# Decoder layer on one core: normalising after the value product, four norms applied on ScalarE, a new group order

**Profile.** How to read it: one execution, slowest core, us unless ns; L and a number is a source line. 1 busy time by engine, 2 the same in 40 slices (tenths; PEclk the granted TensorE clock), 3 DMA queues, 4 the chain that set the end, 5 groups by cost and what they waited for, 6 DMA issues and landing times. The chain is left out here.

```text
span 1576.8 us, 25925 instructions
## 1 busy us (share of the span) xinstructions
PE 1355.6 (86%) x6811; PEld 979.6 (62%) x6834; DVE 1253.2 (79%) x3362; ACT 712.7 (45%) x1413; POOL 768.3 (49%) x706
## 2 busy tenths in 40 slices
PE   5867999999999999999968888888888885599997
PEld 4655666666666666666646766676666664466665
DVE  5976777777777777777567999999999977699996
ACT  4654443444444444444424334333443341477775
POOL 1214555555555555555344555555555553354454
PEclk9988998999999999999959999999999998799999
DMA  3451000000000000000001101010011000000000
GB/s 106 131 151 45 1 1 1 0 0 0 0 0 0 0 0 0 0 0 1 1 16 22 21 9 22 11 17 16 12 20 17 8 9 1 0 21 20 20 20 27
DMA packets 96768, 29.48 MB, mean 19 GB/s; under 512 B 55940, under 2 KB 96300, under 8 KB 96708
## 3 DMA queue, kind: packets, MB, share of 16 engines
q1 hardware_dynamic: 96708, 28.77, 8.0%
HBM read 19.51 MB, written 4.19 MB: 15 GB/s over the span
## 5 line engine op out<-in xcount | busy, mean ns | idle before, releaser
L722 POOL TENSOR_TENSOR b_hl<-b_hf,b_hh 128x512 fp32r<-128x512 f32 (+1 forms) x176 | 225.6, 1288 | 257.1 <-ACT b_hh L915 257.1
L930 ACT ACTIVATE b_sg<-b_psG 128x512 f32<-128x512 f32 (+1 forms) x224 | 133.4, 596 | 270.9 <-PE b_psG L839 266.9
L1132 DVE TENSOR_TENSOR b_mu<-b_psU,b_sg 128x512 f32<-128x512 f32 x176 | 120.2, 689 | 145.1 <-PE b_psU L839 143.2
L915 ACT ACTIVATE b_hh<-b_hf 128x512 fp32r<-128x512 f32 (+1 forms) x224 | 139.1, 621 | 1.9 <-DVE b_hf L1119 1.9
L2310 POOL TENSOR_TENSOR d_hq<-d_hc,d_big 128x512 bf16<-128x512 f32 x64 | 82.3, 1285 | 107.3 <-DVE d_hc L2393 106.4
L1119 DVE TENSOR_TENSOR b_hf<-b_psW,b_mu 128x512 f32<-128x512 f32 x176 | 119.7, 680 | 0.0
L1781 POOL TENSOR_TENSOR c_pn<-c_pr,c_iv 128x616 f32<-128x616 f32 x64 | 81.7, 1276 | 72.4 <-DVE c_iv L1940 51.8
L216 DVE TENSOR_SCALAR c_n<-c_y,c_ln_mean,c_ln_rstd 128x128 f32<-128x128 f32 x192 | 107.4, 639 | 10.9 <-POOL c_ln_rstd L229 10.5
L964 POOL TENSOR_TENSOR b_ex<-ebase,b_dif 128x8 f32<-128x8 f32 x64 | 106.9, 1697 | 11.5 <-DVE b_dif L1027 10.5
L809 PE MATMUL b_psY<-b_hl,dh 128*128 128x512 f32 (+1 forms) x224 | 108.8, 486 | 1.1 <-DVE b_hl L722 0.7
L1682 ACT ACTIVATE c_pT<-c_psP 128x512 f32<-128x512 f32 x64 | 38.1, 595 | 141.7 <-PE c_psP L1486 141.7
(11 more groups left out here) (307 smaller groups left out, 3642.9 us busy)
## 6 DMA issues: line engine op xcount, KB each, us to landing
X<-in_x SPq DMA_DIRECT2D x16, 256.0 KB, 3.1
out_x<-X SPq DMA_DIRECT2D x16, 256.0 KB, 2.3
ctxs<-in_ctx SPq DMA_DIRECT2D x16, 154.0 KB
mski<-in_mask_BxS_if SPq DMA_DIRECT2D x16, 154.0 KB, 4.1
ctxv<-in_ctx SPq DMA_DIRECT2D x16, 154.0 KB
c_ctxs<-in_ctx SPq DMA_DIRECT2D x16, 154.0 KB
c_kbd<-c_kT SPq DMA_DIRECT2D x128, 19.2 KB, 1.9
c_vp<-c_vs SPq DMA_DIRECT2D x64, 19.2 KB
```

The lines of the kernel that those rows point to most:

```text
L722: eng.tensor_tensor(hl[0:m, q, :], hf[0:m, q, :], hh[0:m, q, :].bitcast(F32), ALU.subtract).then_inc(ready, 1)
L915: act.activation(hh[0:m, q, :], hf[0:m, q, :], ACT.Copy).then_inc(hh_ready, 1)
L930: act.activation(sg[0:m, j % 2, :], psG[j % 2][0:m, :], ACT.Silu).then_inc(sg_ready, 1)
L1132: v.tensor_tensor((hf if j < ST else mu)[0:m, q, :], psU[j % 2][0:m, :], sg[0:m, j % 2, :], ALU.mult).then_inc(mu_ready, 1)
```

**Timings so far.**

| | before |
|---|---|
| time, median of 3 runs | 1573.32 us (1572.49 to 1581.24) |
| profiled execution, span | 1576.8 us |
| TensorE (PE) busy | 1355.6 us, 86% |
| VectorE (DVE) busy | 1253.2 us, 79% |
| ScalarE (ACT) busy | 712.7 us, 45% |
| GpSimd (POOL) busy | 768.3 us, 49% |

**Computes.**

```python
def _layernorm(x, axis=-1, eps=1e-05):
    m = jnp.mean(x, axis=axis, keepdims=True)
    v = jnp.var(x, axis=axis, keepdims=True)
    return (x - m) / jnp.sqrt(v + eps)
...
        scores = jnp.where(diag[None, :, :], scores, -jnp.inf)   # self attention: diagonal alone
        attn = jax.nn.softmax(scores, axis=-1)
        sa = jnp.einsum('bnm,bmc->bnc', attn, v) @ sa_out_w.T + sa_out_b
        x = _ln(tgt + sa, ln1_g, ln1_b)
        d = Cx // H
        ...
        a = jax.nn.softmax(jnp.einsum('bhnd,bhmd->bhnm', qh, kh) / jnp.sqrt(jnp.float32(d)), axis=-1)
        ca = jnp.einsum('bhnm,bhmd->bhnd', a, vh).transpose(0, 2, 1, 3).reshape(Bx, N, Cx)
        ca = ca @ mha_out_w.T + mha_out_b
        x = _ln(x + ca, ln2_g, ln2_b)
        ff = jax.nn.relu(x @ lin1_w.T + lin1_b) @ lin2_w.T + lin2_b
        return _ln(x + ff, ln3_g, ln3_b)
...
    x = x + jnp.tanh(g_xattn[1]) * _L1_xattn_ref(_layernorm(x, axis=-1), ctx_1024, ...)
```

**Change tried.** The exponentials go to the transposes and the value product as they are. The value matrix gets eight more columns, ones in the rows of each head, so that the product also gives each head's sum of exponentials. VectorE then multiplies the product by the inverse sums, and TensorE transposes that result (before, the product came out transposed). The four norms are applied on ScalarE as scale and bias; GpSimd works out the bias. The lists of all engines are put in another order.

```diff
+        def fold_pool(pool, g, slot, tiles, sems):
+            negmean, var, vareps, rstd_t, shift_t = (t[:, slot, :] for t in tiles[4:])
...
+            pool.tensor_tensor(vareps, var, eps_tile[:, :], ALU.add).then_inc(eps, 1)
+            pool.wait_ge(eps, g + 1)
+            pool.tensor_tensor(rstd_t, vareps, half_neg[:, :], ALU.pow).then_inc(rstd, 1)
+            pool.wait_ge(rstd, g + 1)
+            pool.tensor_tensor(shift_t, negmean, rstd_t, ALU.mult).then_inc(shift, 1)
+
+        def fold_apply(act, g, slot, src, dst, tiles, sems):
+            rstd_t, shift_t = tiles[7], tiles[8]
+            act.wait_ge(sems[5], g + 1)
+            for b in range(GB):
+                i = act.activation(dst(b), src(b), ACT.Identity, bias=shift_t[:, slot, b:b + 1],
+                                   scale=rstd_t[:, slot, b:b + 1])
+            i.then_inc(sems[6], 1)
...
-            vp = sb(st, "c_vp", [P, 2, GB, NC, D])
+            DV = D + H
+            vp = sb(st, "c_vp", [P, 2, GB, NC, DV])
...
-            psO = bank(st, "c_psO")
+            psPV = bank(st, "c_psPV")
+            psO, psCT = psPV[:, 2 * P:2 * P + DV], psPV[:, 0:2 * P]
...
                     def keys(g):
-                        pe.wait_ge(y1_ready, g + 1)
+                        if later(g, 2):
+                            pe.wait_ge(y2_ready, g - 1)
+                        else:
+                            pe.wait_ge(y1_ready, g + 1)
...
                         for c in range(NC):
-                            i = pe.matmul(at(psO, b), vp[0:chunk[c], slot, b, c, :], pT[0:chunk[c], b % 2, c, :],
+                            i = pe.matmul(psO, pT[0:chunk[c], b % 2, c, :], vp[0:chunk[c], slot, b, c, :],
                                           start=(c == 0), stop=(c == NC - 1))
                         i.then_inc(pv_done, 1)
...
+                    def headsT(g, b):
+                        pe.wait_ge(cn_ready, GB * g + b + 1)
+                        pe.transpose(at(psCT, b % 2), cn[:, b % 2, :], ident[:, :]).then_inc(ct_done, 1)
...
# TensorE, group: the order after (scores(g, 0) and probsT(prv, 3) stand before it as they did)
                             lin2(pp, 0)
                         if prv is not None:
+                            headsT(prv, GB - 2)
                             pv(prv, GB - 1, other)
                         if pp is not None:
                             lin2(pp, 1)
-                        if prv is not None:
-                            out_proj(prv, other)
-                        scores(g, 1, p, slot)
-                        probsT(g, 0)
                         if nxt is not None:
                             t0(nxt)
                             ctxT(nxt, p if slot == 0 else p + 1, other)
-                        pv(g, 0, slot, p)
+                        scores(g, 1, p, slot)
+                        probsT(g, 0)
+                        if prv is not None:
+                            headsT(prv, GB - 1)
                         if nxt is not None:
                             self_attention(nxt)
                             values(nxt)
+                        pv(g, 0, slot, p)
                         scores(g, 2, p, slot)
+                        if prv is not None:
+                            out_proj(prv, other, nxt is not None)
                         probsT(g, 1)
+                        headsT(g, 0)
                         if nxt is not None:
                             keys(nxt)
+                        pv(g, 1, slot)
                         if prv is not None:
                             t2(prv)
-                        pv(g, 1, slot)
-                        if prv is not None:
-                            lin1(prv, 0)
-                            lin1(prv, 1)
                         scores(g, 3, p, slot)
                         probsT(g, 2)
                         if nxt is not None:
                             t1(nxt)
+                        headsT(g, 1)
+                        if prv is not None:
+                            lin1(prv, 0)
+                            lin1(prv, 1)
+                        if nxt is not None:
+                            q(nxt)
+                        pv(g, 2, slot)
                         if prv is not None:
                             lin1(prv, 2)
                             lin1(prv, 3)
-                        if nxt is not None:
-                            q(nxt)
-                        pv(g, 2, slot)
...
# ScalarE, group: the order after, from exps(g, 2)
+                        exps(g, 2)
+                        if nxt is not None:
                             c_k(nxt, nxt_p, other)
-                        c_probsT(g, 1)
+                            apply1(nxt, other)
+                        if prv is not None:
+                            apply2(prv, other)
+                        c_probsT(g, 2)
+                        c_ca(g, slot, 0)
                         if prv is not None:
                             c_t2(prv)
...
# GpSimd
-                        pool.tensor_tensor(pn[:, b % 2, :, :], pr[:, b % 2, :, :],
-                                           iv[:, b % 2, :].unsqueeze(2).broadcast_to([P, H, M]), ALU.mult)\
-                            .then_inc(pn_ready, 1)
...
# VectorE
-                    def softmax_b(g, b):
-                        v.wait_ge(exp_ready, GB * g + b + 1)
-                        v.tensor_reduce(sm[:, b % 2, :], pr[:, b % 2, :, :], AX.X, ALU.add).then_inc(sum_ready, 1)
...
-                        v.reciprocal(iv[:, b % 2, :], sm[:, b % 2, :]).then_inc(inv_ready, 1)
+                    def normalise(g, b):
+                        v.wait_ge(pv_done, GB * g + b + 1)
+                        v.reciprocal(iv[:, b % 2, :], psO[:, D:DV]).then_inc(inv_ready, 1)
...
+                        v.tensor_tensor(cn[:, b % 2, :].rearrange("p (h d) -> p h d", h=H),
+                                        psO[:, 0:D].rearrange("p (h d) -> p h d", h=H),
+                                        iv[:, b % 2, :].unsqueeze(2).broadcast_to([P, H, HD]), ALU.mult)\
+                         .then_inc(cn_ready, 1)
...
                             moments0(nxt, other)
+                        if prv is not None:
+                            normalise(prv, GB - 2)
                         softmax_a(g, 0)
-                        softmax_b(g, 0)
+                        if prv is not None:
+                            normalise(prv, GB - 1)
                         if pp is not None and later(pp, 1):
                             add_x(pp - 1)
-                        if nxt is not None:
-                            apply0(nxt, other)
+                        softmax_a(g, 1)
                         if pp is not None:
                             third_sum(pp)
+                        if nxt is not None:
+                            first_sum(nxt)
+                            moments1(nxt, other)
+                        normalise(g, 0)
+                        softmax_a(g, 2)
                         if prv is not None:
                             second_sum(prv, other)
-                        softmax_a(g, 1)
-                        if prv is not None:
                             moments2(prv, other)
-                        softmax_b(g, 1)
...
+                        normalise(g, 1)
                         if pp is not None:
                             moments3(pp, slot)
                         softmax_a(g, 3)
```

More of the change, by code:

```diff
@@ L218, in norm_apply, with fold_sems, fold_tiles, fold_moments @@
             i.then_inc(sems[5], 1)
+        def fold_sems(tag):
+            return [sem(f"{tag}_{what}") for what in ("stats", "step", "moments", "eps", "rstd", "shift", "normed")]
+        def fold_tiles(stack, tag):
+            return norm_tiles(stack, tag) + (sb(stack, f"{tag}_shift", [P, 2, GB]),)
+        def fold_moments(v, g, slot, src, tiles, sems):
+            stt, sums, diff, diff2, negmean, var = (t[:, slot] for t in tiles[:6])
+            stats, step, moments = sems[:3]
+            for b in range(GB):
+                i = v.bn_stats(stt[:, b, :], src(b))
+            i.then_inc(stats, 1)
+            v.wait_ge(stats, g + 1)
+            v.tensor_tensor(diff, stt[:, :, 1], stt[:, :, 4], ALU.subtract)
+            v.tensor_tensor(sums, stt[:, :, 1:3], stt[:, :, 4:6], ALU.add).then_inc(step, 1)
+            v.wait_ge(step, 2 * g + 1)
+            v.tensor_scalar(negmean, sums[:, :, 0], -0.5, None, ALU.mult)
+            v.scalar_tensor_tensor(out=diff2, in0=diff, scalar=0.25, in1=diff, op0=ALU.mult, op1=ALU.mult)\
+             .then_inc(step, 1)
+            v.wait_ge(step, 2 * g + 2)
+            v.scalar_tensor_tensor(out=var, in0=sums[:, :, 1], scalar=1.0 / D, in1=diff2,
+                                   op0=ALU.mult, op1=ALU.add).then_inc(moments, 1)
+        def fold_pool(pool, g, slot, tiles, sems):
+            negmean, var, vareps, rstd_t, shift_t = (t[:, slot, :] for t in tiles[4:])
```

(80 more changed lines are left out.)

131 lines of the change are left out of this document (52 added, 79 removed).

**Forecast.** VectorE paced the kernel before; after the change, waits in TensorE's new list plus some 25 us of products at full clock make 31 us per group, as now. Predicted 1572 us, range 1538 to 1598, no change likeliest.

**Effect.** Change in run time: +1.8%.

The changed kernel took 1604.37 us (median of 4 runs, 1600.0 to 1606.54) against 1573.84 us for the kernel before: ratio 1.0184, 95% interval 1.0158 to 1.0209. It is slower by 1.8%. Its profiled execution spans 1597.8 us.

The account below looks back on a forecast made before the run.

Parts of the forecast that it names:

- VectorE's relief: Decoder group: VectorE loses norm applications (9 us) and four sums (3 us), regains about 2, leaving about 19 of 29 us.
- The relief is turned into waits: New TensorE list: waits of 2.5, 1.3, 1 and 1.2 us plus some 25 us of products make 31 us per group.
- The clock: TensorE in the decoder groups: the waits drop its clock, a further 1.5 us per group, giving about 1597 us.
- the strongest way to the other side: The clock-drop case, about 1597 us, slower; slower by over 1% was given a chance of 0.27.
- The start of the stage: Decoder stage: the timeline was taken to repeat about every 31.6 us, once per group, 16 times; no separate start term.
- The norm on ScalarE: ScalarE per group: gains sixteen instructions of about 0.27 us, going from 12 to about 17 us.
- The 2.5 us: TensorE's wait before the second norm's transposes: second sum, moments, root and four applications, with only 2.3 us of products meanwhile.
- The gain by busy time: Decoder group falls to TensorE's 27.6 us, 4 us less, kernel about 1510 us; stated but not expected.

**Why the prediction was wrong.**

The main cause: the new order of TensorE's list puts the transposes of the second norm's result 3.1 us ahead of that result, and with three shorter waits TensorE stands for 6.0 us in each group, on top of some 25 us of products; behind the long wait its clock falls, so that the next scores take up to 2.3 us and not 1.20, and the group loses another 1.6 us. So the relief of VectorE, 10 us per group, bought nothing: a steady group (the mean of the last twelve intervals) went from 31.63 to 32.72 us, 13 us in twelve groups, and the start of the stage lost some 13 us as well. With the same work in an order without these waits the kernel took 1510 us and not 1604.

- **VectorE's relief: right.** Forecast was a fall from 29 to about 19 us of work per group. It fell from 29.2 to 19.3 (360.46 of 390 us with a 31.63 us group; 241.25 of 410 with a 32.72 us group).
- **The relief is turned into waits: right, in the sum by some luck.** Forecast were waits of 2.5, 1.3, 1.2 and 1.0 us, 6.0 in sum, which with 25 us of products at full clock make a group of 31 us, against 31.6 before. Measured were 3.1, 1.1, 1.0 and 0.8, again 6.0: the first was forecast 0.6 too short and the others together 0.6 too long. When ten products whose output is never read were put into the longest wait and kept the clock up, the steady group was 31.10 us.
- **The clock: the step that failed.** The forecast priced it at 1.5 us per group and 1597 us, but left it out of the sum and kept it as the strongest way to the other side. It happened, and its price was right: with the longest wait filled, the granted clock went from 0.94 to 1.00, the steady group from 32.72 to 31.10 us and the kernel from 1604 to 1580 us. The reason to expect it was in view: before, a wait of 2.2 us was followed by half a linear layer at 2.84 us and not 1.95, and the forecast itself lengthened the longest wait. The Trainium skill, "TensorE: Matmul & The Clock Gate", Part 1, "The HAM clock gate", says that the array's clock is halved after idling and restored by work; the trace agrees, 0.58 behind the wait of 3.19 us and 1.00 when it was filled.
- **The start of the stage: a term put at nothing.** The forecast counted 16 equal groups. The first three intervals between query copies took 79.2 us before and 95.7 after; with the copies beginning 3.5 us earlier within the stage that is a loss of 13 us. With the wait filled they still took 92.9 us, and that kernel stayed 0.35% slower than the one before although its steady group is shorter. With both parts of the change in the old order they took 78.4 us, so this loss too comes with the new order. One wait of 5.8 us for context loads, 1.8 before, is part of it; for the rest the cause stays open. Together: 24 us for the clock and the 10 us that the start loses even with the clock kept up, less 6 us for steady groups that are 0.5 us shorter than before at full clock, make 28 of the 30.5 us measured.
- **In these kernels the clock mattered only where TensorE set the pace.** In the kernel before, eight products without use after the first scores took the clock from 0.96 to 1.00 and the time did not move (0.9998, 0.9976 to 1.0020), because VectorE was busy 360 of 390 us. So the low clock that was seen there cost nothing, and that of the changed kernel cost 24 us.
- **The norm on ScalarE: mis-sized.** 0.27 us per application was taken from a plain copy of nearly the same size; measured was 0.48, and four in a row took 1.65 us where the wait's sum had some 1.1. That is as much as the 0.6 us by which the longest wait was forecast too short, but not the only error, and the others cancel. The 2.5 us are the second sum, the moments, the root and the applications (0.67, 1.6, some 1.4 and 1.1) less 2.3 us of products; the softmax step that the forecast names ahead of them is not in this sum, and it held the second sum back by 0.7 us behind the end of the output projection. In its turn TensorE reached the transposes 3.4 us behind that end and not 2.3, with the wait ahead of the keys in between. The Trainium skill, "ScalarE: Activation LUTs", section "What ACT_TABLE_LOAD costs", gives 186 ns plus 0.833 ns per column, and about 93 ns more for each of scale and bias that comes from memory: an estimate of 479 ns by that page for 128 columns and both. The trace agrees, with 481 ns.
- **Neither part of the change is slow.** In the old order the norms on ScalarE alone took 1511 us and the value product alone 1511 us (each 0.959 of before). Both together in the old order took 1534 us, and 1520 us after one copy was moved. The gain by busy time that the prediction worked out and did not believe, about 1510 us, was there to be had: the changed work in an order without the waits took 1510 us, and 1494 us when the context loads were issued earlier as well. That the first of these meets the number to the microsecond is luck: forecast was a group of 27.6 us, measured 26.9.
- **Why the parts don't add** is shown in part only: with either alone TensorE is already the busiest engine (297 of 320 us with the norms alone, 293 with the value product alone), so that the second relief of VectorE has little left to give, and its extra steps open single waits. With both in the old order TensorE was busy 270 of 300 us, where it was 279 with the norms alone. One of these waits, for a copy that stood behind a norm on ScalarE, was moved away: the kernel took 1520 us and not 1534, and 8 us of that lie in the twelve steady groups.

**What to carry to other kernels.**

When an engine that sets the pace is relieved, the next limit can be not another engine's work but, as here, the order of an engine's own list: for each entry of the new list, count the time from the start of the chain that feeds it to its turn, and compare it with the chain's length. Take the length of a repeated group as a mean over the repetitions behind the start, and look at the start by itself: a mean over both mixes two things. Where a wait of TensorE is forecast and TensorE's list sets the pace, put the slower products behind it into the sum, and not among the ways to be wrong. Where a change bundles a relief with a new order, run the relief in the old order too: here each half of it was worth 4% and both together 2.4%, and the new order cost more than that.

**What the runs showed of the hardware.**

- Adding work can make a kernel faster: ten products whose output is never read, 2.39 us in each group, made the changed kernel 24 us faster by keeping TensorE's clock up.
- VectorE's tiny operations can be held up by GpSimd. The 128x4 difference of the moments took 1.23 us at 957.55 us, beside a GpSimd product on SBUF of 1.26 us that began at 957.50; both ended within 0.02 us of each other, and the median of the small operation is 0.166 us. In every steady group this operation of the last norm took 1.1 to 1.2 us. It was not isolated in a run of its own. The Trainium skill, "SBUF — State Buffer", section "SBUF: two separate sides", says that VectorE and GpSimd share a pair of ports under an exclusive lock; the trace agrees.
